# A mixture-of-experts decoder layer on one core: the register load of the next block's expert number is issued after the down product and the turn of rows instead of after the up product

## The chip, the core and the metric

The kernel runs on one core of a Trainium2 chip. The core has a matrix engine (TensorE; PE in the profile, with its weight loads in a row of their own, PEld), a vector engine (VectorE, DVE), an activation engine (ScalarE, ACT), a general engine (GpSimd, POOL) and a queue for transfers (SyncE, SP). Each runs its own list of instructions in order, and semaphores tie them together. The metric is the device time of one execution in microseconds (us). Before the change it is 687.96 us, the median of three runs (687.85 to 688.5).

## What is computed

One decoder layer over 64 sequences of 64 tokens with 128 channels, all in fp32: self-attention, cross-attention, and a feed-forward layer with one shared expert and two of eight routed experts for each token, each of the three with a residual and a layer norm behind it. The change lies in the third part:

```python
gates = jax.nn.sigmoid(xf @ Wg)
vals, idx = jax.lax.top_k(gates, TOP_K)              # 2 of 8 experts
vals = vals / vals.sum(axis=-1, keepdims=True)
w = jnp.zeros((T, E), x.dtype).at[jnp.arange(T)[:, None], idx].add(vals)
shared = jax.nn.silu(xf @ Ws1) * (xf @ Ws3) @ Ws2
h = jax.nn.silu(jnp.einsum('td,edf->tef', xf, We1)) * jnp.einsum('td,edf->tef', xf, We3)
routed = jnp.einsum('tef,efd,te->td', h, We2, w)
out = (shared + routed) / (N_SHARED + TOP_K)
```

## The kernel before

Self-attention and cross-attention come first, up to about 495 us of the profiled execution. Tokens are then sorted by expert, each expert's rows filled up to whole blocks of 128 rows, so that a block belongs to one expert. There are 110 blocks: 10 of the shared expert (n = 0 to 9), 43 routed blocks of the first 18 tiles of tokens (n = 10 to 52), 35 routed blocks of the other 14 tiles (n = 53 to 87), and 22 more of the shared expert (n = 88 to 109). Which expert a routed block belongs to is known only on the chip: the sort leaves the numbers in a table in SBUF (`rt_expert`), and TensorE's instruction stream reads one number into a register for each routed block. The addresses of that expert's weights are worked out from the register.

The loop over n on TensorE is a software pipeline, written out by hand. In step n:

- `up(n)` multiplies the turned rows of block n with the expert's two up matrices: three matrix products of 512 columns (lines 1159 to 1161), the rows and weights being split in a high and a low part. It waits for the low part of the rows from VectorE (line 1151).
- `expert(n + 1)` (line 1137) reads the next block's expert number: one `TENSOR_LOAD` and two further instructions that belong to it (`FUSED_REGOPS`, `SEQ_ASSERT`). For a shared block it returns a constant and issues nothing, so there are 78 loads, one in each of the steps n = 9 to 86.
- `drain(n)` does what is left of the cross-attention and of the second sort, in steps up to 13.
- `down(n - 2)` multiplies the hidden rows of block n - 2 with the expert's down matrix (lines 1180 and 1181). It waits for ScalarE's copy `ff_ht` of the turned hidden rows (line 1174) and for VectorE to have taken the product before (line 1176). For a routed block each product has a register instruction ahead of it that works out the weights' address.
- `rows_in(n + 2)` turns the rows of block n + 2 (line 1148, a product with the identity).
- `turn_hidden(n - 1)` turns the hidden rows of block n - 1 in two halves (line 1170, waits at 1164 and 1166).

ScalarE makes the silu (line 1619), the high part of the rows (1613) and the copy `ff_ht` (1625). VectorE makes the product of silu and gate (1392), takes the down product out (1398 or 1403) and makes the low part of the rows (1385). In the first routed steps VectorE also runs the second sort. A finished chunk of routed rows, eight blocks in most cases, is stored to memory by SP (line 930), and POOL gathers the rows back for each token (line 1710), after all chunks of a half are stored. VectorE adds them up, and the last layer norm ends the program.

Of the kernel before, what the change touches and what calls it, by code (L numbers as in the profile page):

```python
# [797 lines left out]
def cross_and_experts(nc, sem, const, sa, pr, load_first, load_rest, m, fm, total, ps, ctx, cn, cn_in, act, mean, rstd, ident, wqk, wvu, bk, y_bias, power, eps, one, ff,  # L798
# [27 lines left out]
    N = ROUTED + PAIRS  # L826
# [10 lines left out]
    def shared(n):  # L837
        if n < FRONT:
            return n
        return n - ROUTED if n >= FRONT + ROUTED else None  # L840
# [62 lines left out]
    def where(n):  # L903
        half, b = (0, n - FRONT) if n < FRONT + BLOCKS[0] else (1, n - FRONT - BLOCKS[0])
        c = [hi > b for _, hi in CHUNKS[half]].index(True)
        return half, c, b - CHUNKS[half][c][0], b

    def source(n):
        if shared(n) is not None:
            return act[:, shared(n), :]  # L910
        half, c, at, _ = where(n)
        return rows[half][c][:, at, :]

    with nc.Block() as block:
# [62 lines left out]
        def _(pe):  # L977
# [153 lines left out]
            def expert(n):  # L1131
                if shared(n) is not None:
                    return E
                half, _, _, b = where(n)
                if b == 0:
                    pe.wait_ge(halves[half]["gates"], SORTED)
                return pe.value_load(halves[half]["expert"][0:1, b:b + 1], min_val=0, max_val=E)

            def rows_in(n):
                if shared(n) is None:  # L1140
                    half, c, at, _ = where(n)
                    if at == 0:
                        pe.wait_ge(x_in[half][c], 16)
                if n == 0:
                    pe.wait_ge(s["v"], 4 * STEPS)
                else:
                    pe.wait_ge(f["lo"], n)
                nc.tensor.transpose(ps_x[:, 0:P], source(n), ident[:, :]).then_inc(f["xt_ps"], 1)  # L1148

            def up(n, e):  # L1150
                pe.wait_ge(f["lo"], n + 1)
                if n >= 2:
                    pe.wait_ge(f["mul"], n - 1)
                else:
                    pe.wait_ge(s["shift"], 2 * STEPS)
                u = ps_u[n % 2][:, :].unsqueeze(1)
                x_hi, x_lo = (t[:, P * (n % 2):P * (n % 2) + P] for t in (t_hi, t_lo))
                w_hi, w_lo = w13_hi[:, ds(e, 1), :], w13_lo[:, ds(e, 1), :]
                nc.tensor.matmul(u, x_hi, w_hi, start=True, stop=False)  # L1159
                nc.tensor.matmul(u, x_hi, w_lo, start=False, stop=False)  # L1160
                nc.tensor.matmul(u, x_lo, w_hi, start=False, stop=True).then_inc(f["up"], 1)  # L1161

            def turn_hidden(n):
                pe.wait_ge(f["mul"], n + 1)
                if n:
                    pe.wait_ge(f["ht"], n)
                else:
                    pe.wait_ge(s["v"], 4 * STEPS)
                for c in range(2):
                    ins = nc.tensor.transpose(ps_h[:, P * c:P * c + P], hidden[:, n % 2, P * c:P * c + P], ident[:, :])  # L1170
                ins.then_inc(f["h_ps"], 1)

            def down(n, e):
                pe.wait_ge(f["ht"], n + 1)
                if n:
                    pe.wait_ge(f["y"], n)
                else:
                    pe.wait_ge(s["yt"], STEPS - 1)
                y = ps_z[:, 0:D].unsqueeze(1)
                nc.tensor.matmul(y, ht[:, n % 2, 0:P], w2[:, ds(e, 1), 0, :], start=True, stop=False)  # L1180
                nc.tensor.matmul(y, ht[:, n % 2, P:2 * P], w2[:, ds(e, 1), 1, :], start=False, stop=True).then_inc(f["down"], 1)  # L1181

            def drain(n):
                last = STEPS - 1
                if n in (5, 8):
                    i = 14 if n == 5 else 15
                    free_late(pe, "x2", i)
                    turn_x2(i, late_bank("x2", i))
                if n in (6, 9):
                    i = 14 if n == 6 else 15  # L1190
                    gate_logits(i, late_bank("x2", i))
                if n == 0:
                    values(last, 0, late_bank, free_late)
                if n == 1:
                    turn_prob(last, 1, late_bank, free_late)
                if n == 2:
                    values(last, 1, late_bank, free_late)
                if n == 3:
                    free_late(pe, "y", last)
                    output(last, late_bank("y", last))  # L1200
                if n == 5:
                    free_late(pe, "out", last)
                    turn_out(last, late_bank("out", last))
                if n == RANKED:
                    pe.wait_ge(halves[1]["gates"], COUNTED)
                    free_late(pe, "ranks", 1)
                    rank_sums(nc, r, halves[1], late_bank("ranks", 1)[:, 0:2 * E])
# [26 lines left out]
            e = {0: expert(0)}  # L1234
            for n in range(N + 2):
                if n < N:
                    up(n, e[n])
                if n + 1 < N:
                    e[n + 1] = expert(n + 1)
                drain(n)  # L1240
                if n >= 2:
                    down(n - 2, e[n - 2])
                if n + 2 < N:
                    rows_in(n + 2)
                if 1 <= n <= N:
                    turn_hidden(n - 1)

# [624 lines left out]
```

## Time and profile before

| | us |
|---|---|
| median of three runs | 687.96 |
| the profiled execution, device time | 688.02 |
| its span in the trace | 686.3 |
| PE busy (matmul) | 640.5 |
| PEld busy (weight loads) | 545.1 |
| DVE busy | 542.9 |
| ACT busy | 414.7 |
| POOL busy | 314.9 |

Times in the trace count from the start of the span. Matmuls overlap each other and their ends are modelled, so a gap on TensorE is read more safely from the weight loads (PEld) than from the matmuls: each matmul has its weight load, and the next starts when there is work. [...] In brackets behind a row stands how long the engine was idle before it and what ended that idle time; "issue" there means that no semaphore of another engine that the profile sees ended it.
### The profile page before, as it was taken

The page shows a single profiled execution, that of the slowest core. Times are in us where ns is not written, and L with a number is a line of the kernel's source. Part 1 is how long each engine was busy: PE and PEld are TensorE (multiplying, and loading weights), DVE is VectorE, ACT ScalarE, POOL GpSimd, SP SyncE. Part 2 cuts the span into 40 slices and gives each one's busy share as a digit, 9 for nine tenths or more (in the row PEclk, how much of TensorE's full clock was granted, in tenths as well). Part 3 has the DMA queues.
Part 4 walks back from the last instruction along what each step waited for, and adds up shares of the span by engine and source line. Part 5 has one row for each costly group of instructions (what it writes and reads, how often), then busy time and mean ns, then how long its engine had stood idle before and what let it go on. Part 6 is the DMA issues. An engine that isn't in the chain of part 4 may idle for free.

```text
span 686.3 us, 25727 instructions
## 1 busy us (share of the span) xinstructions
PE 640.5 (93%) x10344; PEld 545.1 (79%) x10344; DVE 542.9 (79%) x1406; ACT 414.7 (60%) x978; POOL 314.9 (46%) x320
## 2 busy tenths in 40 slices
PE   6999999999899999999999999998979999999990
PEld 3777777778799999999999988997857777777870
DVE  7899999974698877887797999876585555787887
ACT  3677776652666666666666665666556555565650
POOL 4457666534443224332222214777317601774671
PEclk9999999997999999999999999999999999999995
DMA  8222121000400000000000000111513362333133
GB/s 264 85 64 64 47 64 53 4 2 26 109 11 26 25 26 25 26 3 10 11 10 11 10 11 18 36 33 37 156 42 91 101 165 55 84 84 89 52 93 100
DMA packets 52066, 38.10 MB, mean 56 GB/s; under 512 B 3952, under 2 KB 48496, under 8 KB 51952
## 3 DMA queue, kind: packets, MB, share of 16 engines
q1 hardware_dynamic: 47856, 28.07, 14.3%
q0 software_dynamic: 4096, 8.40, 4.2%
q8 instruction: 86, 1.41, 0.9%
q14 instruction: 28, 0.23, 0.1%
HBM read 19.94 MB, written 16.52 MB: 53 GB/s over the span
## 4 chain that ended last, share of the span: by engine, by line
PE 80%; DVE 15%; ACT 2%; issue 2%; ACTq 0%; POOL 0%; DVEq 0%; POOLq 0%
PE banks L1180 5%; PE banks L1029 5%; PE banks L1002 5%; PE banks L170 5%; PE banks L1003 4%; PE banks L1004 4%; PE banks L226 4%; PE banks L1039 3%; PE banks L1161 3%; PE banks L1050 3%; PE banks L1159 3%; PE banks L147 3%; PE banks L1160 3%; PE banks L1181 3%; PE banks L1170 3%; DVE ca_top L1276 3%
## 5 line engine op out<-in xcount | busy, mean ns | idle before, releaser
L1686 POOL TENSOR_TENSOR ca_prob<-ca_prob,ca_rsum 128x1024 f32<-128x1024 f32 x32 | 60.9, 1904 | 162.8 <-DVE ca_rsum L1288 162.8
L322 POOL TENSOR_TENSOR sa_prob<-sa_logit,sa_top 128x512 f32<-128x512 f32 x64 | 65.4, 1043 | 57.2 <-DVE sa_top L270 54.2
L1710 POOL DMA_INDIRECT ff_back<-y_sorted,rt_pos x64 | 61.1, 954 | 63.0 <-DMA y_sorted<-ff_rows 44.1
L1392 DVE TENSOR_TENSOR ff_hidden<-ff_gated,banks 128x256 f32<-128x256 f32 x110 | 46.2, 420 | 48.4 <-ACT ff_gated L1619 47.5
L561 POOL DMA_INDIRECT x_sorted<-act,rt_pos x64 | 62.1, 971 | 42.2 <-DVE rt_pos L546 24.0
L1002 PE MATMUL banks<-ca_t_hi,ca_wqk 128*128 128x256 f32 x256 | 78.1, 305 | 3.5 <-issue 2.0
L1003 PE MATMUL banks<-ca_t_hi,ca_wqk 128*128 128x256 f32 x256 | 73.4, 287 | 0.0
L1004 PE MATMUL banks<-ca_t_lo,ca_wqk 128*128 128x256 f32 x256 | 73.2, 286 | 0.0
L1180 PEld LDWEIGHTS banks<-w,ff_ht 128*128 128x128 f32 x220 | 32.8, 188 | 41.0 <-issue 32.6
L1556 ACT ACTIVATE ca_o<-banks 128x512 fp32r<-128x512 f32 x64 | 34.8, 595 | 50.6 <-PE banks L1050 50.6
L1619 ACT ACTIVATE ff_gated<-banks 128x256 f32<-128x256 f32 x110 | 42.2, 384 | 32.9 <-PE banks L1161 32.8
L1276 DVE TENSOR_REDUCE ca_top<-banks 128x8 f32<-128x512 f32 x64 | 41.0, 683 | 25.2 <-PE banks L1029 25.1
L1180 PE MATMUL banks<-w,ff_ht 128*128 (+1 forms) x220 | 51.8, 317 | 9.0 <-issue 3.5
L371 ACT ACTIVATE sa_pt<-banks 128x512 f32<-128x512 f32 x64 | 34.8, 595 | 39.6 <-PE banks L226 39.6
L1613 ACT ACTIVATE ca_t_hi<-banks 128x128 fp32r<-128x128 f32 x110 | 30.5, 277 | 40.1 <-PE banks L1148 40.0
L1002 PEld LDWEIGHTS banks<-ca_t_hi,ca_wqk 128*128 128x128 f32 x256 | 49.7, 194 | 6.2 <-issue 2.2
L1293 DVE TENSOR_TENSOR ca_o<-banks,ca_o 128x512 fp32r<-128x512 f32 x64 | 41.1, 684 | 15.7 <-ACT ca_o L1556 15.5
L1159 PE MATMUL banks<-w_hi,ca_t_hi 128*128 (+1 forms) x110 | 52.7, 479 | 0.0
L1269 DVE TENSOR_TENSOR ca_qk<-banks,bk 128x512 f32<-128x512 f32 x64 | 43.1, 674 | 8.9 <-PE banks L1004 7.5
L1003 PEld LDWEIGHTS banks<-ca_t_hi,ca_wqk 128*128 128x128 f32 x256 | 49.8, 195 | 0.0
L1004 PEld LDWEIGHTS banks<-ca_t_lo,ca_wqk 128*128 128x128 f32 x256 | 49.6, 194 | 0.0
L264 DVE TENSOR_TENSOR sa_logit<-banks,table 128x1024 f32<-128x1024 f32 x32 | 39.2, 1225 | 12.2 <-PE banks L147 12.2
(222 smaller groups left out, 1959.1 us busy)
## 6 DMA issues: line engine op xcount, KB each, us to landing
x_sorted<-zeros SPq DMA_DIRECT2D x9, 512.0 KB, 3.0
ff_rows<-x_sorted SPq DMA_DIRECT2D x8, 512.0 KB, 6.1
y_sorted<-ff_rows SPq DMA_DIRECT2D x8, 512.0 KB, 3.3
ca_cn<-in_ctx SPq DMA_DIRECT2D x16, 128.0 KB, 2.2
ca_w_raw<-in_L_ffn_We SPq DMA_DIRECT2D x16, 128.0 KB, 2.2
w<-in_L_ffn_We SPq DMA_DIRECT2D x2, 512.0 KB, 5.3
x_sorted<-act,rt_pos POOLq DMA_INDIRECT x64, 2.2
ff_back<-y_sorted,rt_pos POOLq DMA_INDIRECT x64, 2.6
```

What stands on the lines that cost most here:

```text
L322: nc.gpsimd.tensor_tensor(heads(prob[:, i % 2, part]), heads(logit[:, i % 2, part]), over_keys(top[:, i % 2, hs]), ALU.subtract).then_inc( ...
L561: nc.gpsimd.indirect_dma_start(h["x"], bass.IndirectOffsetOnAxis(h["pos"][:, k, at:at + 1], 0), act[:, t, :], None).then_inc(h["sent"], 16)
L1002: nc.tensor.matmul(to, hi[:, w], x_hi, start=True, stop=False)
L1003: nc.tensor.matmul(to, lo[:, w], x_hi, start=False, stop=False)
L1004: ins = nc.tensor.matmul(to, hi[:, w], x_lo, start=False, stop=True)
L1159: nc.tensor.matmul(u, x_hi, w_hi, start=True, stop=False)
L1180: nc.tensor.matmul(y, ht[:, n % 2, 0:P], w2[:, ds(e, 1), 0, :], start=True, stop=False)
L1269: nc.vector.tensor_tensor(k[:, 2 * n:2 * n + 2, :], bank("k", n)[:, :].rearrange("p (c t) -> p c t", c=2), over_keys(bk[:, 2 * n:2 * n + 2 ...
L1276: nc.vector.tensor_reduce(top[:, p, 8 * side:8 * side + 8], heads(ps_s[side][:, :]), AX.X, ALU.max).then_inc(s["top"], 1)
L1392: nc.vector.tensor_tensor(hidden[:, n % 2, :], gated[:, n % 2, :], ps_u[n % 2][:, FF:2 * FF], ALU.mult).then_inc(f["mul"], 1)
L1686: nc.gpsimd.tensor_tensor(heads(prob[:, p, :]), heads(prob[:, p, :]), over_keys(rsum[:, p, :]), ALU.mult).then_inc(s["norm"], 1)
L1710: nc.gpsimd.indirect_dma_start(back[half][:, kth, t, :], None, h["y"], bass.IndirectOffsetOnAxis(h["pos"][:, kth, t:t + 1], 0)).then_inc(h ...
```

## The change

The two lines that read the next expert number move down in the loop, behind `drain`, `down` and `rows_in`, and ahead of `turn_hidden`. Nothing is added or removed, and the number is still read one step before `up` needs it.

```diff
             for n in range(N + 2):
                 if n < N:
                     up(n, e[n])
-                if n + 1 < N:
-                    e[n + 1] = expert(n + 1)
                 drain(n)
                 if n >= 2:
                     down(n - 2, e[n - 2])
                 if n + 2 < N:
                     rows_in(n + 2)
+                if n + 1 < N:
+                    e[n + 1] = expert(n + 1)
                 if 1 <= n <= N:
                     turn_hidden(n - 1)
```

On TensorE's instruction stream a step of a routed block reads like this before, from one load to the next up product (an `ISA` row is a register or semaphore instruction; `ff_ht` is ScalarE's copy, `w` the down weights, `w_hi` and `w_lo` the two parts of the up weights, `ff_rows` the rows of a block):

```order
L1137 TENSOR_LOAD rt_expert
L1137 ISA x2
L1180 ISA
L1180 MATMUL banks<-w,ff_ht 128x128
L1181 ISA
L1181 MATMUL banks<-w,ff_ht 128x128
L1148 MATMUL banks<-ident,ff_rows_0 128x128
L1170 MATMUL banks<-ident,ff_hidden 128x128 x2
L1159 ISA
L1159 MATMUL banks<-w_hi,ca_t_hi 128x512
```

The load stands between the last up product and the register instruction of line 1180. After the change the same stretch of TensorE's stream, from the end of one up product to the start of the next, reads:

```order
L1161 MATMUL banks<-w_hi,ca_t_lo 128x512
L1180 ISA
L1180 MATMUL banks<-w,ff_ht 128x128
L1181 ISA
L1181 MATMUL banks<-w,ff_ht 128x128
L1148 MATMUL banks<-ident,ff_rows_0 128x128
L1137 TENSOR_LOAD rt_expert
L1137 ISA x2
L1170 MATMUL banks<-ident,ff_hidden 128x128 x2
L1159 ISA
L1159 MATMUL banks<-w_hi,ca_t_hi 128x512
```

The load and its two instructions now stand behind the down product and the turn of rows, directly ahead of the two halves of `turn_hidden`. No other instruction has moved, and the lists of the other engines are the same.

## Rows read from the trace of the kernel before

**Rows 1.** The page, chain that ended last, by engine.

```profile
PE 80%; DVE 15%; ACT 2%; issue 2%; ACTq 0%; POOL 0%; DVEq 0%; POOLq 0%
```

**Rows 2.** Busy time by stretch; columns in the first line, PEclk the granted clock.

```profile
core 0: us, PE busy (x) PEld busy (x) DVE busy (x) ACT busy (x) POOL busy (x), PEclk, DMA share, GB/s
...
498.00:514.50 16.50, 12.73 (x79) 9.92 (x80) 15.04 (x56) 8.37 (x24) 2.48 (x3) 1.00 0.14 35
514.50:630.00 115.50, 112.06 (x692) 86.89 (x691) 73.41 (x259) 67.97 (x207) 60.91 (x64) 1.00 0.35 95
...
650.00:686.30 36.30, 17.98 (x113) 13.86 (x111) 30.07 (x130) 12.70 (x36) 17.57 (x19) 0.78 0.33 93
```

**Rows 3.** Waits, 514.5 to 630 us: total us, times, longest.

```profile
PEld banks L1180 <- issue: 25.7, 69, 1.0
...
PE banks L1180 <- issue: 3.4, 8, 0.5
```

**Rows 4.** Timeline of one routed step, weight loads: start, duration, line.

```profile
540.74 0.30 PEld L1180 LDWEIGHTS banks<-w,ff_ht 128*128 128x128 f32 x2 [0.34 <-issue]
...
541.18 0.14 PEld L1148 LDWEIGHTS banks<-ident,ff_rows 128*128 128x128 f32 x1
541.29 0.25 PEld L1170 LDWEIGHTS banks<-ident,ff_hidden 128*128 128x128 f32 x2
541.51 0.19 PEld L1159 LDWEIGHTS banks<-w_hi,ca_t_hi 128*128 128x128 f32 x1
541.62 0.19 PEld L1160 LDWEIGHTS banks<-w_lo,ca_t_hi 128*128 128x128 f32 x1
541.86 0.19 PEld L1161 LDWEIGHTS banks<-w_hi,ca_t_lo 128*128 128x128 f32 x1
542.33 0.30 PEld L1180 LDWEIGHTS banks<-w,ff_ht 128*128 128x128 f32 x2 [0.29 <-issue]
```

**Rows 5.** Timeline of the same step, ScalarE.

```profile
541.82 0.38 ACT L1625 ACTIVATE ff_ht<-banks 128x256 f32<-128x256 f32 x1
```

**Rows 6.** Same step, instruction stream by line: ns min/median/max, first to last start.

```profile
L1180 PEldq FUSED_REGOPS  x1: 46/46/46, 540.6 to 540.6; - x1
L1181 PEldq FUSED_REGOPS  x1: 46/46/46, 540.8 to 540.8; - x1
L1166 PEldq EVENT_SEMAPHORE  x1: 51/51/51, 540.9 to 540.9; - x1
L1160 PEldq ALU_OP  x1: 32/32/32, 541.2 to 541.2; - x1
L1137 PEldq TENSOR_LOAD <-rt_expert x1: 296/296/296, 541.4 to 541.4; - x1
L1176 PEldq EVENT_SEMAPHORE  x1: 51/51/51, 542.0 to 542.0; - x1
L1180 PEldq FUSED_REGOPS  x1: 46/46/46, 542.2 to 542.2; - x1
```

**Rows 7.** Line 1137, 514.5 to 630 us, same columns.

```profile
L1137 PEldq TENSOR_LOAD <-rt_expert x69: 296/302/983, 514.5 to 628.6; - x69
```

**Rows 8.** A step with a long load: line 1137, then the weight loads' timeline.

```profile
L1137 PEldq TENSOR_LOAD <-rt_expert x1: 934/934/934, 544.6 to 544.6; - x1
...
545.04 0.19 PEld L1161 LDWEIGHTS banks<-w_hi,ca_t_lo 128*128 128x128 f32 x1
546.10 0.30 PEld L1180 LDWEIGHTS banks<-w,ff_ht 128*128 128x128 f32 x2 [0.87 <-issue]
```

**Rows 9.** Timeline of one shared step, no load in it: weight loads and ScalarE.

```profile
640.38 0.30 PEld L1180 LDWEIGHTS banks<-w,ff_ht 128*128 128x128 f32 x2 [0.21 <-ACT ff_ht L1625]
...
641.46 0.38 ACT L1625 ACTIVATE ff_ht<-banks 128x256 f32<-128x256 f32 x1
...
641.89 0.19 PEld L1180 LDWEIGHTS banks<-w,ff_ht 128*128 128x128 f32 x1 [0.21 <-ACT ff_ht L1625]
```

**Rows 10.** Waits, 498 to 514.5 us.

```profile
PE banks L1180 <- DVE ff_total L1403: 2.2, 2, 1.4
```

**Rows 11.** Waits, 634 to 650 us.

```profile
POOL ff_back L1710 <- DMA y_sorted<-ff_rows: 10.6, 1, 10.6
```

## The prediction

> **What bounds the kernel now.** I read the chain that ended last first: 80% of it is TensorE [rows 1]. The busy times by stretch then show where the moved load lives: from 514.5 to 630 us TensorE's matmuls cover 112.06 of 115.5 us, and VectorE, ScalarE and POOL are all under 74 us [rows 2]. That looks like a full TensorE. The waits of this stretch say otherwise: the weight load of the down product (line 1180) finds its engine idle 69 times for 25.7 us in all, 0.37 us a time, put down to "issue" [rows 3]. So each routed step has a gap, always at one place.
>
> One step shows what the gap is. The weight loads of line 1180 start at 540.74 and 542.33, so the step takes 1.59 us. Inside it line 1148 follows at +0.44 us, line 1170 at +0.55 and line 1159 at +0.77, close on each other [rows 4]. The first idle time comes behind line 1161. At that point the instruction stream has long passed the register load: the load starts at 541.4, and the semaphore instruction behind it (line 1176) at 542.0 [rows 6]. What it waits for is ScalarE: the copy `ff_ht` runs from 541.82 to 542.20 [rows 5], the register instruction of line 1180 starts at 542.2 [rows 6], and the weights load at 542.33. So the step is a ring: turn of the hidden rows (line 1170), copy on ScalarE, down product, turn of rows, turn of the next hidden rows. Its parts are 0.55 us from the down product's weights to line 1170's, 0.91 us from there to the end of `ff_ht`, and 0.13 us to the next down product: 1.59 us.
>
> The shared steps at the end have no load, and are the control: from 640.38 to 641.89 is 1.51 us, with the copy ending at 641.84 as the releaser [rows 9]. The same ring holds there. So nearly all of the load is hidden at its old place: it runs while the three up products stream and ScalarE makes the copy, and its stream reaches line 1180's wait 0.2 us before the copy is done.
>
> **Where it isn't hidden now.** In 8 of the 69 steps the matmuls themselves stand still before line 1180, for 3.4 us in all [rows 3]. One of them is the step at 544.6: its load takes 0.934 us instead of about 0.30 [rows 7, 8], and the weights of line 1180 come at 546.10 with 0.87 us of idle time where the usual step has 0.29, so 0.58 us late. I put 8 x 0.58 = 4.6 us of the time now down to long loads.
>
> **The change, part by part.** Nothing is added or removed: 78 loads with two instructions each, moved. What leaves the old place frees only what was exposed there, the overhang of the long loads. What matters is what covers the load at the new one. There it stands behind line 1148 and ahead of line 1170, inside the ring.
>
> Step one, when it starts. Today the semaphore instruction of line 1166 stands at that place in the stream, at 540.9 [rows 6], which is +0.16 us after the down weights' start at 540.74. The stream can be there so early since it runs ahead of the array: the load of rows 6 starts at 541.4, while the weights of lines 1159 to 1161, which stand before it, load from 541.51 on [rows 4]. Ahead of it there is, however, little to run: it has just been held by the wait for `ff_ht`, so behind it are only the down product and line 1148.
>
> Step two, how long until line 1170 can load its weights. The step with the long load shows the whole path bare: from the load's start at 544.6 to the next weights at 546.10 are 1.5 us, of which the load is 0.93 and the rest 0.55 to 0.57: the two instructions that belong to the load, a semaphore instruction and the register instruction of line 1180 [rows 8]. That last one isn't on the new path. In the stream of rows 6 the five steps from line 1180's instruction at 540.6 to line 1160's at 541.2 (lines 1153 and 1159, not shown, lie between) take 0.12 us each, so 0.43 us is left. With the median load of 0.302 us [rows 7], line 1170 can start 0.73 us after the load does.
>
> Step three, the difference. 0.16 + 0.73 = 0.89 us after the down weights, against 0.55 us today: 0.34 us later. The starts in the stream are given to 0.1 us, so this is good to about 0.1 us either way. I take 0.33. As line 1170 is in the ring, and nothing else in the ring gets shorter, each step grows by this: 1.59 to 1.92 us. Between line 1148's weights and line 1170's a new gap of about 0.33 us opens, and the gap before line 1180 stays.
>
> Step four, the sum. 69 steps x 0.33 = 22.8 us. The long loads: 8 x 0.58 = 4.6 us go, and 8 x (0.934 - 0.302) = 5.1 us come back, since at the new place the whole surplus lies in the ring: +0.5 us. The first nine loads lie before 514.5 us, where VectorE, with the second sort, is busy 15.04 of 16.5 us [rows 2] and line 1180 waits for VectorE for 2.2 us [rows 10]. There TensorE has slack, and I take 0.5 us, between 0 and 9 x 0.33 = 3 us. Behind the loop everything hangs on the last routed block: POOL stands 10.6 us until the last routed rows are stored [rows 11], so it has no backlog that could swallow the delay, and the shared steps follow in TensorE's order. All of it moves along one for one. Sum: 22.8 + 0.5 + 0.5 = 23.8 us on the profiled execution's own 688.02 us (span 686.3 and 1.7 around it), which is 0.06 above the median: 711.8 us.
>
> [...]
>
> **The rivals.** (1) The load is hidden at the new place as well, and nothing changes. It would be so if line 1170 could start as soon as the load itself is over: 0.16 + 0.30 = 0.46 us, before the 0.55 us at which the array is free. Then the ring stays at 1.59 us and the time at 688. For it: the stream does run ahead of the array in rows 4 and 6. Against: rows 8 show 0.55 us and more between the load's end and the next weights. The point is 0.09 us of handing over, and the trace has five times that. [...] Chance 4%.
>
> (2) Faster: the load is hidden, and the long loads too, since each now has the turn of rows and the down product as cover and a short step afterwards can make up for the rest. It needs (1) and a long load of no more than about 0.4 us at the new place, as when the load meets the store of a chunk at another moment. The price is the 4.6 us that go: 683.4 us. Chance 3%.
>
> [...] Chance 2%.
>
> (4) The load starts only when the array has finished what is ahead of it, line 1148, and not at +0.16 us. Then it starts about 0.7 us after the down weights, and each step grows by about 0.9 us, 62 us in all: 750 us. Against it is the load of rows 6, which starts while line 1170 is still streaming. Chance 1%.
>
> **How the numbers follow.** My forecast has 90%: 711.8 us. Its own range takes 0.22 to 0.43 us a step (69 x 0.22 = 15.2, 69 x 0.43 = 29.7), 0 to 3 us for the first nine, and long loads between none left (minus 4.6) and a little worse than today (plus 2). The ends don't fall together, so I give 702 to 720. The rivals lie outside it and hold 10%. About 0.2% is what a measurement of this kernel can tell from no change. Slower by more than that: the forecast and rivals 3 and 4, 93%. Within: rival 1, 4%. Faster: rival 2, 3%.
>
> **What would show it.** In the changed trace: the start of line 1137's load should be about 0.1 to 0.2 us behind the down weights' start; line 1170's weights should find the engine idle for about 0.33 us in each of the 69 steps, by "issue"; the step from one line 1180 to the next should be about 1.92 us, the shared steps still 1.51 us; the granted clock 1.00. If the step is still 1.59 us, the cover was longer than I think (rival 1), and step two is wrong; if it is over 2.1 us, the start was (rival 4). If the stretch before the 19th block grows by 3 us, VectorE's slack wasn't there.

## The result and the profile after

The changed kernel takes 707.66 us (median of four runs, 705.85 to 708.74) against 688.04 us for the kernel before, run beside it. The ratio is 1.0282, with a 95% interval of 1.0258 to 1.0305: 19.6 us slower. The forecast was 711.8 us, a growth of 23.8 us.

The profiled execution has a span of 705.3 us, 19.0 more than before. The busy times by stretch of the changed kernel (columns as in [rows 2]):

```profile
498.00:518.00 20.00, 17.10 (x94) 12.00 (x94) 16.54 (x61) 10.48 (x29) 4.87 (x5) 1.00 0.11 31
518.00:652.00 134.00, 123.72 (x693) 88.11 (x692) 69.48 (x260) 72.22 (x208) 58.35 (x61) 1.00 0.31 84
...
668.00:705.30 37.30, 19.00 (x119) 14.70 (x118) 31.03 (x134) 13.50 (x38) 18.41 (x20) 0.80 0.34 92
```

The same number of matmuls and weight loads, within two, that took 115.5 us in [rows 2] now takes 134.0. The granted clock of the stretch is still 1.00. Line 1137 gives the growth without a choice of edges:

```profile
L1137 PEldq TENSOR_LOAD <-rt_expert x69: 297/302/617, 516.4 to 648.5; - x69
```

From the first of the same 69 loads to the last it is 132.1 us, against 628.6 - 514.5 = 114.1 in [rows 7]. So 18.0 of the 19.0 us lie between these loads, 0.26 us for each of the 68 steps between them. The load itself is as long as before, 0.302 us in the median, but the longest is 0.617 instead of 0.983.

The waits from 518 to 652 us (total, times, longest):

```profile
PEld banks L1170 <- issue: 19.7, 60, 0.5
...
PEld banks L1180 <- issue: 13.7, 65, 0.3
...
PEld banks L1170 <- DVE ff_hidden L1392: 4.7, 8, 0.7
```

Before, the only weight load of this stretch that found TensorE idle by "issue" was line 1180's [rows 3]. Now line 1170's does too, in nearly every step. One usual step, weight loads, then ScalarE, then the instruction stream (x2 on line 1180 or 1181 is one product with two weight loads: line 1180 has 140 of them behind 70 register instructions from 518 to 652 us):

```profile
553.37 0.30 PEld L1180 LDWEIGHTS banks<-w,ff_ht 128*128 128x128 f32 x2 [0.17 <-issue]
553.59 0.30 PEld L1181 LDWEIGHTS banks<-w,ff_ht 128*128 128x128 f32 x2
553.81 0.14 PEld L1148 LDWEIGHTS banks<-ident,ff_rows 128*128 128x128 f32 x1
554.25 0.20 PEld L1170 LDWEIGHTS banks<-ident,ff_hidden 128*128 128x128 f32 x2 [0.30 <-issue]
554.50 0.19 PEld L1159 LDWEIGHTS banks<-w_hi,ca_t_hi 128*128 128x128 f32 x1
...
555.24 0.30 PEld L1180 LDWEIGHTS banks<-w,ff_ht 128*128 128x128 f32 x2 [0.21 <-issue]
```

```profile
554.72 0.39 ACT L1625 ACTIVATE ff_ht<-banks 128x256 f32<-128x256 f32 x1 [0.22 <-PE banks L1170]
```

```profile
L1137 PEldq TENSOR_LOAD <-rt_expert x1: 306/306/306, 553.5 to 553.5; - x1
L1137 PEldq FUSED_REGOPS  x1: 151/151/151, 553.9 to 553.9; - x1
L1137 PEldq SEQ_ASSERT  x1: 18/18/18, 554.1 to 554.1; - x1
L1166 PEldq EVENT_SEMAPHORE  x1: 51/51/51, 554.2 to 554.2; - x1
```

Line 1148 follows the down weights at +0.44 us as before [rows 4]. Line 1170 comes at +0.88 instead of +0.55, at the moment when the stream has got through the load, its two instructions and the semaphore instruction of line 1166. The next line 1180 is at +1.87 instead of +1.59. From line 1170's start to the end of ScalarE's copy (555.11) it is 0.86 us, 0.05 us less than in [rows 4, 5]: the weight loads of line 1170's two halves take 0.20 us here, behind an idle stretch of the array, and 0.25 there.

A step with a long load, beside the one of [rows 8]:

```profile
L1137 PEldq TENSOR_LOAD <-rt_expert x1: 615/615/615, 565.0 to 565.0; - x1
```

```profile
566.01 0.20 PEld L1170 LDWEIGHTS banks<-ident,ff_hidden 128*128 128x128 f32 x2 [0.67 <-DVE ff_hidden L1392]
```

The row names VectorE as the releaser, but that product, at 565.43, is the next block's; the one that line 1170 turns here started at 563.52. What line 1170 follows is the load, 0.615 us from 565.0 and 0.4 us of instructions behind it. The shared steps at the end are unchanged:

```profile
660.98 0.30 PEld L1180 LDWEIGHTS banks<-w,ff_ht 128*128 128x128 f32 x2 [0.21 <-ACT ff_ht L1625]
...
662.50 0.30 PEld L1180 LDWEIGHTS banks<-w,ff_ht 128*128 128x128 f32 x2 [0.22 <-ACT ff_ht L1625]
```

That is 1.52 us a step, 1.51 in [rows 9].

### The profile page after: what moved, and what is told of

It reads as the page before. It is cut to its first block, busy times and chain, and to the rows that moved or that the text cites. A ratio compares the mean times of both kernels' runs of the same rounds, so it can differ in the third digit from the quotient of the medians.

```text
span 705.3 us, 25727 instructions
## 1 busy us (share of the span) xinstructions
PE 653.6 (93%) x10344; PEld 546.0 (77%) x10344; DVE 538.2 (76%) x1406; ACT 419.6 (59%) x978; POOL 314.8 (45%) x320
## 4 chain that ended last, share of the span: by engine, by line
PE 79%; DVE 15%; issue 3%; ACT 2%; ACTq 0%; POOL 0%; DVEq 0%; POOLq 0%
PE banks L1170 5%; PE banks L1029 5%; PE banks L1002 5%; PE banks L170 4%; PE banks L1159 4%; PE banks L1003 4%; PE banks L1004 4%; PE banks L226 4%; PE banks L1180 4%; PE banks L1161 3%; PE banks L1039 3%; PE banks L1160 3%; PE banks L147 3%; PE banks L1050 3%; DVE ca_top L1276 3%; PE banks L1181 3%
## 5 line engine op out<-in xcount | busy, mean ns | idle before, releaser
L1625 ACT ACTIVATE ff_ht<-banks 128x256 f32<-128x256 f32 x110 | 42.4, 385 | 22.7 <-PE banks L1170 22.5
L1170 PE MATMUL banks<-ident,ff_hidden 128*128 128x128 f32 x220 | 44.1, 282 | 11.3 <-DVE ff_hidden L1392 3.3
L1180 PE MATMUL banks<-w,ff_ht 128*128 (+1 forms) x220 | 47.5, 297 | 3.6 <-DVE ff_total L1403 1.7
```

## The experiments

The theory tested, called the ring theory in the expectations: the load costs the time by which it delays the turn of the hidden rows (line 1170), or what else of the ring stands behind it on TensorE's stream, and nothing where the stream has time to spare. The main rival: it costs because the number is read too close to the up product that uses it. All kernels below compute the same output. Edits are shown against the changed kernel, those at the old place against the kernel before.

**The number read a whole step before its use, at the new place.**

```diff
-            e = {0: expert(0)}
+            e = {0: expert(0), 1: expert(1)}
 ...
-                if n + 1 < N:
-                    e[n + 1] = expert(n + 1)
+                if n + 2 < N:
+                    e[n + 2] = expert(n + 2)
                 if 1 <= n <= N:
                     turn_hidden(n - 1)
```

> The load stands at the new place but reads the number of the block after the next, so it lies a whole step before its use. Ring theory: the place is what counts, 707 us as in the changed kernel, within 1.5 us. Rival (distance to its use): the wait goes, about 688 us.

Measured: 707.34 us (706.71 to 709.39), ratio to the kernel before 1.0288 (1.0262 to 1.0315), the same as the changed kernel. The gap before line 1170 is there too (waits, 519 to 652 us):

```profile
PEld banks L1170 <- issue: 19.2, 58, 0.5
```

A whole step more between the load and its use changes nothing at this place; the rival falls.

**The load right ahead of its use, behind the turn.**

```diff
                 if n + 2 < N:
                     rows_in(n + 2)
-                if n + 1 < N:
-                    e[n + 1] = expert(n + 1)
                 if 1 <= n <= N:
                     turn_hidden(n - 1)
+                if n + 1 < N:
+                    e[n + 1] = expert(n + 1)
```

> The load stands one piece later still, behind the turn of the hidden rows and directly ahead of the up product that uses the number. Ring theory (the load costs what it delays the turn of the hidden rows, line 1170): the turn now goes first, so the ring of 1.59 us a step is untouched; the up product's first weights come at about 1.0 us instead of 0.77 us after the down weights and its last ones end about 1.55 us after them, just before the next down product is due. So the load is hidden again: 688 us, at most 693 with the long loads. Rival (the load costs because the number is read too close to its use): this is the closest of all, so at least the 707 us of the changed kernel.

Measured: 694.31 us (693.12 to 695.65), ratio 1.0098 (1.0077 to 1.012). It is 13 us under the changed kernel, though the number is read last of all, which is against the rival again. But it is over the 688 to 693 us that I expected. One step, weight loads:

```profile
599.24 0.30 PEld L1180 LDWEIGHTS banks<-w,ff_ht 128*128 128x128 f32 x2 [0.29 <-issue]
...
599.79 0.25 PEld L1170 LDWEIGHTS banks<-ident,ff_hidden 128*128 128x128 f32 x2
600.36 0.19 PEld L1159 LDWEIGHTS banks<-w_hi,ca_t_hi 128*128 128x128 f32 x1 [0.32 <-issue]
...
600.94 0.42 PEld L1180 LDWEIGHTS banks<-w,ff_ht 128*128 128x128 f32 x2
```

Line 1170 is in its old place, +0.55 us. Line 1159 comes at +1.12 us, not at about 1.0: behind the load there are also a semaphore instruction of line 1153 and a register instruction of line 1159, which I had left out. (The two listings of the stream in the section on the change leave out the semaphore instructions as well.) The up product then ends so late that the down product, next on the array, starts behind it without a gap, at +1.70 us. So the load no longer delays line 1170, and in this step the order on the array sets the pace instead. Of the 68 routed steps of this run 65 lie between 1.59 and 1.95 us.

**The load one piece earlier, between the down product and the turn of rows.**

```diff
                 if n >= 2:
                     down(n - 2, e[n - 2])
+                if n + 1 < N:
+                    e[n + 1] = expert(n + 1)
                 if n + 2 < N:
                     rows_in(n + 2)
-                if n + 1 < N:
-                    e[n + 1] = expert(n + 1)
                 if 1 <= n <= N:
                     turn_hidden(n - 1)
```

> The load stands one piece earlier than in the changed kernel, between the down product and the turn of rows (line 1148). Ring theory: the stream is at the load at the same moment, 0.15 us after the down weights, but line 1148 no longer covers any of it, so line 1170 comes 0.11 us later: step 1.97 us instead of 1.87, 69 x 0.11 = 7.6 us, 715 us. Rival (distance to its use): the number is read earlier, so the time is that of the changed kernel, 707 us, or less.

Measured: 706.58 us (705.79 to 707.74), ratio 1.0269 (1.0246 to 1.0293). My 715 us missed. A usual step:

```profile
560.81 0.30 PEld L1180 LDWEIGHTS banks<-w,ff_ht 128*128 128x128 f32 x2 [0.19 <-issue]
...
561.60 0.14 PEld L1148 LDWEIGHTS banks<-ident,ff_rows 128*128 128x128 f32 x1 [0.27 <-issue]
561.71 0.21 PEld L1170 LDWEIGHTS banks<-ident,ff_hidden 128*128 128x128 f32 x2
...
562.71 0.30 PEld L1180 LDWEIGHTS banks<-w,ff_ht 128*128 128x128 f32 x2 [0.22 <-issue]
```

```profile
L1166 PEldq EVENT_SEMAPHORE  x1: 51/51/51, 561.6 to 561.6; - x1
```

Line 1148 lost the load as cover, as expected, and line 1170 is 0.11 us behind it. But the semaphore instruction of line 1166, which stands bare behind the load in the changed kernel, now runs while line 1148 does. One cancels the other: line 1170 at +0.90 us, a step of 1.90 us. This run doesn't tell the theories apart, since the rival allowed 707 us too.

**Two loads at the new place, the first one's number unused.**

```diff
                 if n + 1 < N:
+                    expert(n + 1)
                     e[n + 1] = expert(n + 1)
```

> Two loads in place of one at the new place, the first one's number unused. Ring theory: nothing covers the second one, so each step grows by a whole load with its two instructions, 0.57 us to the assertion and 0.08 us to the next, 0.65 us: 69 x 0.65 = 45 us and up to 5 us for the first nine, 752 to 758 us. Rival (the place costs a fixed amount, whatever stands there): 707 to 715 us.

Measured: 759.21 us (757.8 to 760.62), ratio 1.1035 (1.1 to 1.1071): 51.6 us over the changed kernel, 0.66 us for each of the 78 loads, and just over the 752 to 758 us expected. These are two runs only. A usual step:

```profile
600.56 0.30 PEld L1180 LDWEIGHTS banks<-w,ff_ht 128*128 128x128 f32 x2 [0.21 <-issue]
...
602.07 0.20 PEld L1170 LDWEIGHTS banks<-ident,ff_hidden 128*128 128x128 f32 x2 [0.93 <-DVE ff_hidden L1393]
...
603.07 0.30 PEld L1180 LDWEIGHTS banks<-w,ff_ht 128*128 128x128 f32 x2 [0.21 <-issue]
```

Line 1170 at +1.51 us instead of +0.88, the step 2.51 instead of 1.87: 0.64 us for the second load, nothing of it covered.

**Two loads at the old place.** The same line, added at the place of before.

> Two loads in place of one at the old place, behind the up product. Ring theory: there the stream has about 0.2 us to spare before line 1180's wait for the copy, so of the second load's 0.65 us about 0.44 us show in each of the 69 steps: 69 x 0.44 = 30 us, 715 to 722 us. Rival (the old place hides any load, as the array is busy there): 688 us.

Measured: 729.05 us (727.98 to 730.6), ratio 1.0612 (1.0583 to 1.0641). Over the 715 to 722 us I gave. One step; about half of them (32 of 68) take 2.15 to 2.18 us, 0.05 us less than this one:

```profile
600.66 0.30 PEld L1180 LDWEIGHTS banks<-w,ff_ht 128*128 128x128 f32 x2 [0.88 <-issue]
...
602.88 0.30 PEld L1180 LDWEIGHTS banks<-w,ff_ht 128*128 128x128 f32 x2 [0.92 <-issue]
```

The gap before line 1180 has grown by about 0.6 us, from 0.29 in [rows 4], and about half the steps by 0.57, so of the second load's 0.64 us the old place took up hardly 0.1, not 0.2. In [rows 6] the semaphore instruction of line 1176 stands 0.2 us ahead of line 1180's; but line 1180's own instruction needs about 0.1 us behind it, and that I had counted as spare.

**The load at the new place without its check of bounds.**

```diff
-                return pe.value_load(halves[half]["expert"][0:1, b:b + 1], min_val=0, max_val=E)
+                return nc.values_load(halves[half]["expert"][0:1, b:b + 1], engines=[pe.engine], min_val=0, max_val=E, skip_runtime_bounds_check_because="sorted")
```

The load reads the same number. The whole trace has 78 loads on line 1137 and no other instruction of that line, where the changed kernel has 78 `FUSED_REGOPS` of 0.151 us and 78 `SEQ_ASSERT` of 0.018 us (medians) behind its 78 loads:

```profile
L1137 PEldq TENSOR_LOAD <-rt_expert x78: 295/302/891, 497.3 to 631.5; - x78
```

> The load at the new place without the two instructions that belong to it (the check of the number's bounds); the load alone is left. Ring theory: from the load's start to line 1170's weights it is about 0.30 + 0.13 us instead of 0.72, so line 1170 comes 0.6 us after the down weights, 0.05 us later than in the kernel before, and the array, idle for a moment, does the turn a little faster: step 1.59 to 1.63 us, 688 to 692 us. Rival (the load itself, its read, is what costs): 0.27 us less at most in a step but the gap stays, 700 us or more.

Measured: 687.92 us (686.39 to 689.96), ratio 1.0002 (0.9986 to 1.0017): the whole loss is gone, and the time is at the low end of the 688 to 692 us expected. A usual step:

```profile
601.35 0.30 PEld L1180 LDWEIGHTS banks<-w,ff_ht 128*128 128x128 f32 x2 [0.21 <-issue]
...
601.95 0.21 PEld L1170 LDWEIGHTS banks<-ident,ff_hidden 128*128 128x128 f32 x2
...
602.95 0.30 PEld L1180 LDWEIGHTS banks<-w,ff_ht 128*128 128x128 f32 x2 [0.22 <-issue]
```

Line 1170 at +0.60 us, the step 1.60 us. With the two instructions it was +0.88 us and 1.87 us. So at the new place the load itself is covered but for 0.05 us (line 1170 at +0.55 before), and what belongs to it, 0.28 us, is not.

**The same load right ahead of its use.**

> The load directly ahead of the up product, behind the turn of the hidden rows, without the two instructions of the bounds check. With the check, the step there was 1.72 us, as the up product came 0.36 us late (1.13 instead of 0.77 us after the down weights) and the down product stands behind it on the array. Ring theory, now with all instructions of the stream counted: without the check the up weights come at about 0.28 + 0.30 + 0.26 = 0.84 us, 0.07 us late, and the up product's last weights at 1.18 us, well before the down product is due at 1.59 us. So every usual step is 1.59 us and a part of the long loads is covered: 682 to 687 us. Rival (the place right ahead of the use costs by itself): as with the check, 692 us or more.

Measured: 686.28 us (684.46 to 688.67), ratio 0.9985 (0.9968 to 1.0001), inside the range. With the check, this place gave 694.31.

**One load for four blocks**, without the check, at three places: the old one, the one right ahead of the use, and the new one.

```diff
+            loaded = {}
 ...
-                return pe.value_load(halves[half]["expert"][0:1, b:b + 1], min_val=0, max_val=E)
+                if b % 4 == 0:
+                    hi = min(b + 4, BLOCKS[half])
+                    loaded[half] = nc.values_load_multi_w_load_instructions(
+                        halves[half]["expert"][0:1, b:hi], engines=[pe.engine], min_val=0, max_val=E,
+                        skip_runtime_bounds_check_because="the sort writes numbers from 0 to E")[1]
+                return loaded[half][b % 4]
```

Each of the three traces has 20 loads on line 1141 in place of the 78 on line 1137, and no `FUSED_REGOPS` or `SEQ_ASSERT` behind them.

> A version that may beat both: at the old place one load reads the numbers of four blocks, without the check of bounds, so there are 20 loads instead of 78. If one of these takes up to 0.5 us it is hidden, and the long loads, which came in steps where none of these stands, go with their 4.6 us: 682 to 685 us. If four numbers take four times as long (1.2 us), each shows with about 0.4 us: 20 x 0.4 = 8 us against 5 us that go, 691 us.

> The same place, with one load for four blocks and without the check: 20 loads. Each takes about 0.47 us there was at the old place; the up weights come at about 0.28 + 0.47 + 0.26 = 1.01 us in every fourth step and its last weights at 1.35 us, still ahead of the down product. Ring theory: all hidden, 680 to 684 us, level with or a little under the four-number load at the old place (683.5 us).

> The load of four numbers without the check at the changed kernel's place. Ring theory: steps without a load take 1.59 us, the 17 with one in the stretch take 0.16 + 0.47 + 0.13 - 0.55 = 0.21 us more, less 0.05 us for the quicker turn: 17 x 0.16 = 2.7 us on the 682 us or so of a stretch without late steps, 684 to 687 us. Rival (the place costs in every step): 700 us or more.

Measured: 683.53 us at the old place (ratio 0.9954, 0.9935 to 0.9973), 683.57 right ahead of the use (0.9943, 0.9926 to 0.9961), 685.08 at the new place (0.9974, 0.9959 to 0.9989). Each is inside the range expected, and all three are under both kernels with intervals clear of 1: by about 4 us at the first two places and 2 at the third. The median at the new place is 1.5 us over the other two, with runs that overlap; the two traces don't show where that comes from.

At the old place I had expected the gain from long loads that go. The trace bears that out in part: 68 routed steps take 110.4 us in place of 113.4, and 7 of them are over 1.65 us in place of 13. But the five loads of four that start 0.9 to 1.1 us behind a store of rows by SP are still long, 0.644 to 1.012 us. And one load per block without the check was not run at the old place, so what the missing check does there isn't separated. The load of four, at the old and at the new place:

```profile
L1141 PEldq TENSOR_LOAD <-rt_expert x20: 327/470/1012, 492.3 to 619.5; - x20
```

```profile
L1141 PEldq TENSOR_LOAD <-rt_expert x20: 328/335/775, 493.6 to 621.9; - x20
```

The shortest are alike. At the old place 12 of the 20 are over 0.4 us, at the new one 8, and that moves the median. So 0.470 us is not the price of four numbers, as the expectations for the other two places had it; that is about 0.33 us, the median at both of them (0.334 and 0.335).

## Why the prediction was right, and where a size was off

**What bounds a step: right.** Each routed step is the ring over line 1170, ScalarE's copy and line 1180. What delays line 1170 is paid in each step: the changed kernel, the one with two loads there and the one without the check stand in line with it (line 1170 at +0.88, +1.51 and +0.60 us; steps of 1.87, 2.51 and 1.60).

**Steps one and two, when the load starts and when line 1170 can: right.** The load starts at 553.5, just over 0.1 us behind the down weights, and line 1170 comes at +0.88; I had 0.16 and 0.89.

**Step three: "nothing else in the ring gets shorter" failed.** The turn behind the idle stretch is 0.05 us quicker: its weight loads take 0.20 us (554.25) against 0.25 in [rows 4]. I had a step of 1.92 us, from 0.33; the trace has 1.87, from 0.33 - 0.05 = 0.28. Nor did the gap before line 1180 stay: it is 0.21 us in a usual step, where [rows 4] has 0.29.

**Step four, the long loads: wrong in size.** I let all eight come back at 0.934 us. The longest is now 0.617 us, so at the new place the surplus is 0.32 us at most, not 0.63. The eight long ones left (0.46 to 0.62 us) add up to 1.9 us, against the 4.6 us that I had put down to long loads: a gain of 2 to 3 us where I had a loss of 0.5.

**What I had left out** goes the other way. With 69 x 0.28 = 19.3 us and 2 to 3 us less for the long loads, about 17 us were to be expected; the same loads are 18.0 us further apart. Only 28 of the 68 steps take 1.86 to 1.88 us; the others are some hundredths or tenths longer. In nine of them a further semaphore instruction, of line 1147, stands ahead of the load, and each takes 1.99 us or more. In others one of the load's two instructions comes late: behind the load at 543.5, of 0.324 us, `FUSED_REGOPS` starts only at 544.1, and the step takes 2.06 us. At the old place the same nine steps take 1.60 to 1.75 us, but for one with a long load, so the time to spare there seems to take up part of such delays; no run tests this by itself. This term hides about 1 us of the misses in steps three and four: that much of the forecast's nearness is luck.

**The first nine loads:** I had 0.5 us. The first load starts at 495.4 and the tenth at 516.4; before it was 494.4 and 514.5, so that is about 0.9 us. With the 18.0 us above this makes nearly all of the 19.0.

**"0.2 us before the copy is done" was too much.** By the two loads at the old place it is about 0.1 us. The forecast didn't hang on it, but it says how little made the old place good.

**Rivals.** The load hidden (1 and 2) didn't happen, though it does without the check, at 687.92 us: the distance between hidden and 19.6 us slower is two instructions that put line 1170 at +0.88 us instead of +0.60, 0.28 us in each step. A lower clock (3) did not come: the granted clock stayed at 1.00 from 518 to 652 us, where matmuls cover 123.72 of 134.0 us; no run shows gaps of this size lowering it. The load didn't wait for the array (4): it starts at 553.5, when line 1181's weights (553.59) had not yet started to load.

Not settled: why the long loads got shorter. Before, each of the nine loads over 0.6 us started 0.9 to 1.2 us behind a store by SP. The one at 544.6 came 1.0 us behind this store of a chunk:

```profile
543.58 0.36 SPq L930 DMA_DIRECT2D y_sorted<-ff_rows  x1
```

In the changed kernel each of the eight over 0.45 us started 0.7 to 0.8 us behind a store, the one at 565.0 behind this:

```profile
564.17 0.37 SPq L930 DMA_DIRECT2D y_sorted<-ff_rows  x1
```

So in both traces the long loads stand shortly behind a store. No run moved the store alone, so it is not shown that the store makes them long.

## What to carry to other kernels

In this kernel the register load and the check and semaphore instructions behind it ran in TensorE's own stream, and were hidden only where that stream had time to spare: 688.0 us at the old place, 707.7 at the new one. So count all of them up to the next matmul (0.64 us for a second load with its check, where the load alone is 0.30), not the load alone, and set that against the array work queued ahead. The wait for `ff_ht` used up the stream's lead, and a load soon behind it showed, whether or not the number was needed soon: 706.6 and 707.7 us at the two places nearest behind that wait, 694.3 and 688.0 at the two further on. Where the numbers lie side by side and the kernel can vouch for their range, reading several with one load and without a check is worth a try: here it removed most of the question, with 683.5 to 685.1 us at three places.

## What was not expected of the hardware

Four numbers side by side were read in 0.334 and 0.335 us in the median at two of the places (0.470 at the old one), against 0.302 us for one. The check of bounds cost the stream nearly as much as the load: the second load at the new place, with its check, added 0.64 us to the step, of which the load is 0.30. The weight loads of the turn in two halves took 0.20 us behind an idle stretch, against 0.25 in the middle of other products [rows 4]. And the 0.08 us by which a routed step (1.59 us) is longer than a shared one (1.51 us) lies behind the copy `ff_ht`: with the register instruction of line 1180 between them the weights come 0.13 us after its end [rows 4, 5], in a shared step 0.05 us [rows 9].
